# Row maxima over two key blocks from one product with the key difference, a ScalarE relu and a VectorE add-and-max

**Profiler page.** The page is one execution under the profiler, slowest core; times in us unless marked ns, Lnnn a source line. Parts: engine busy times, 40 slices in busy tenths (PEclk is TensorE's granted clock), DMA queues, the critical chain, the costliest instruction groups (busy, mean ns, idle before and its releaser), DMA issues.

```text
span 4666.5 us, 100471 instructions
## 1 busy us (share of the span) xinstructions
PE 4313.2 (92%) x41241; PEld 2925.2 (63%) x41241; DVE 3774.7 (81%) x5349; ACT 2387.9 (51%) x4536; POOL 2319.5 (50%) x2453
## 2 busy tenths in 40 slices
PE   7999999889998999999799999996996999999968
PEld 4666666656554666666556666664664566666644
DVE  6889888757778999999789999996554899999942
ACT  3666666533344555555355656551441555555521
POOL 3888878737673545455435555553002354545520
PEclk8999999979998999999799999996997999999975
DMA  4222322013331111111001111110001011111000
GB/s 97 82 83 76 84 83 81 30 58 122 113 99 53 35 43 35 43 40 38 23 28 38 40 38 41 38 36 16 3 1 35 26 35 43 35 43 41 30 11 8
DMA packets 78147, 221.59 MB, mean 47 GB/s; under 512 B 9016, under 2 KB 14408, under 8 KB 76312
## 3 DMA queue, kind: packets, MB, share of 16 engines
q1 hardware_dynamic: 77688, 215.16, 15.4%
HBM read 158.73 MB, written 50.26 MB: 45 GB/s over the span
## 4 chain that ended last, share of the span: by engine, by line
PE 73%; DVE 14%; POOL 6%; ACT 4%; issue 2%; DMA 0%; SPq 0%; POOLq 0%; ACTq 0%; DVEq 0%
PE ps L158 70%; DVE wst L601 5%; DVE wst L621 2%; POOL wst L386 2%; POOL cx L373 2%; PE ps L498 1%; ACT wst L569 1%; ACT wst L562 1%; DVE xn L147 1%; POOL cx L380 1%; DVE st L138 1%; PE ps L197 1%; PE ps L210 1%; DVE big L978 1%; DVE x L964 1%
## 5 line engine op out<-in xcount | busy, mean ns | idle before, releaser
L569 ACT ACTIVATE wst<-ps 125x448 f32<-125x448 f32 x3072 | 1505.8, 543 | 1200.5 <-PE ps L158 1197.4
L386 POOL TENSOR_TENSOR wst<-wst 125x256 bf16<-125x256 f32 x1536 | 1137.9, 741 | 1348.6 <-ACT wst L569 1302.8
L601 DVE TENSOR_REDUCE wst<-ps 128x2 f32<-128x1000 f32 (+1 forms) x1408 | 1613.8, 1148 | 198.6 <-PE ps L158 195.1
L158 PE MATMUL ps<-big,cx 128*125 128x448 bf16 (+1 forms) x6144 | 1486.4, 360 | 0.0
L621 DVE TENSOR_TENSOR wst<-wst 125x640 bf16<-125x640 f32 x1536 | 1406.1, 916 | 59.3 <-ACT wst L569 58.1
L158 PEld LDWEIGHTS ps<-cx,wst 125*128 125x128 bf16 x23040 | 1106.9, 98 | 379.3 <-issue 51.0
L158 PE MATMUL ps<-cx,wst 125*128 125x65 bf16 (+2 forms) x23040 | 1207.8, 204 | 30.1 <-POOL wst L386 22.1
L158 PE MATMUL ps<-cx,big 128*128 128x500 bf16 (+1 forms) x3584 | 856.5, 337 | 78.0 <-DVE wst L601 61.5
L158 PEld LDWEIGHTS ps<-big,cx 128*125 128x125 bf16 (+1 forms) x6144 | 726.8, 137 | 302.5 <-issue 85.0
L158 PEld LDWEIGHTS ps<-cx,big 128*128 128x128 bf16 x3584 | 226.3, 98 | 460.8 <-DVE wst L601 351.2
L158 PE MATMUL ps<-xT,wa 128*128 128x448 f32 x640 | 299.1, 581 | 1.2 <-ACT wb L255 0.8
(11 more groups left out here) (197 smaller groups left out, 3770.7 us busy)
## 6 DMA issues: line engine op xcount, KB each, us to landing
cx<-ctxN SPq DMA_DIRECT2D x64, 377.9 KB
cTs<-in_ctxT SPq DMA_DIRECT2D x64, 375.0 KB, 5.1
cx<-in_ctxN SPq DMA_DIRECT2D x64, 375.0 KB
cx<-ctxT SPq DMA_DIRECT2D x64, 375.0 KB, 3.4
ctxN<-cx SPq DMA_DIRECT2D x32, 377.9 KB
ynN<-cx SPq DMA_DIRECT2D x32, 377.9 KB
cx<-ynN SPq DMA_DIRECT2D x32, 377.9 KB
ctxT<-cx SPq DMA_DIRECT2D x32, 375.0 KB, 6.8
```

Source lines behind the costliest of these rows:

```text
L158: return t.matmul(o, l, r, start=start, stop=stop, skip_group_check=True)
L386: g.tensor_tensor(pl[r][0:KP, at:], pf[r][0:KP, at:], pf[r][0:KP, at:].bitcast(BF16)[:, 1::2], ALU.subtract).then_inc(s["plp"], 1)
L569: e.activation(pf[T % 3][0:KP, cols], bank(2 + n2 % 3, 448)[0:KP], ACT.Exp, scale=scale).then_inc(s["ev"], 1)
L601: v.tensor_reduce(o, of, AX.X, ALU.max).then_inc(s["red"], 1)
```

**Starting point.**

| | before |
|---|---|
| median of 3 runs | 4666.33 us (4658.75 to 4667.04) |
| profiled execution | 4668.34 us, span 4666.5 us |
| TensorE busy | 4313.2 us, 92% |
| VectorE busy | 3774.7 us, 81% |
| ScalarE busy | 2387.9 us, 51% |
| GpSimd busy | 2319.5 us, 50% |
| chain that ended last | PE 73%, DVE 14%, POOL 6%, ACT 4% |
| mean granted TensorE clock | 0.942 |

**Task.**

```python
qh = (q @ Wq + bq).reshape(B, LQ, HEADS, D_K).transpose(0, 2, 1, 3)
kh = (k @ Wk + bk).reshape(B, LKV, HEADS, D_K).transpose(0, 2, 1, 3)
vh = (v @ Wv + bv).reshape(B, LKV, HEADS, D_K).transpose(0, 2, 1, 3)
scores = jnp.einsum('bhqd,bhkd->bhqk', qh, kh) * scale
attn = jax.nn.softmax(scores, axis=-1)
out = jnp.einsum('bhqk,bhkd->bhqd', attn, vh)
```

**Modification.** Per batch VectorE computes the difference of key blocks 0 and 1 once, as bf16. For each row block TensorE multiplies the queries with that difference and with key block 1 (one unit), ScalarE writes relu of the first product as bf16 to SBUF, and one VectorE instruction adds the second product to it and takes the maximum along the row. Key block 2 is reduced as before, two row blocks in a unit. There are still 21 products and 11 units: seven "first" and four "rest". In each step TensorE's products now stand ahead of the scores, and VectorE's reduction ahead of its subtraction on line 621; ScalarE's relu stands ahead of the exponentials.

```diff
@@ -89,8 +89,10 @@
         pf = [wst[:, HQ * i:HQ * i + HQ] for i in range(3)]
         pl = [wst[:, 2688 + 448 * i:3136 + 448 * i].bitcast(BF16) for i in range(3)]
         raw = [wst[:, 4032 + 903 * i:4935 + 903 * i].rearrange("p (j c) -> p j c", j=NJ) for i in range(2)]
-        mx = [wst[:, 5838 + 21 * i:5859 + 21 * i].rearrange("p (j c) -> p j c", j=NJ) for i in range(2)]
+        mx = [wst[:, 5838 + 14 * i:5852 + 14 * i].rearrange("p (j c) -> p j c", j=NJ) for i in range(2)]
+        half = wst[:, 5872:6122].bitcast(BF16)
         top = [sb(f"top{i}", [128, NJ], BF16) for i in range(2)]
+        diff = sb("diff", [128, 500], BF16)
         rden = [sb(f"rden{i}", [128, NJ]) for i in range(2)]
         xnf = xn[:, :, :].rearrange("c p d -> c (p d)")
         ob = [xnf[:, 1024 * i:1024 * i + 1024].bitcast(BF16).rearrange("c (h q) -> c h q", h=H) for i in range(2)]
...
@@ -277,6 +279,15 @@
         def turns(T):
             k, r = divmod(T + 16, KT)
             return [(k, n) for n in range(11) if n * KT // 11 == r] if 0 <= k < B else []
+
+        def unit(u):
+            a, i = 2 * (u // 3), u % 3
+            if u == 10:
+                return "rest", ((6, 2),)
+            return ("first", ((a, 0), (a, 1))) if i == 0 else ("first", ((a + 1, 0), (a + 1, 1))) if i == 1 else ("rest", ((a, 2), (a + 1, 2)))
+
+        def halves_to(u):
+            return sum(unit(i)[0] == "first" for i in range(u))
 
         def pair_bank(k, u):
             return 2 if k == 0 and u % 2 else 0
@@ -428,14 +439,14 @@
                 q = 11 * (b0 + k) + u
                 w.wait_ge(s["pd"], 64 * ci + 16 * (k // 8 + 1))
                 wait_keys(w, ci, k)
+                w.wait_ge(s["dif"], b0 + k + 1)
                 if k:
                     w.wait_ge(s["red"], q)
                 elif u >= 2:
                     w.wait_ge(s["red"], q - 1)
-                for n in range(2 * u, min(2 * u + 2, 21)):
-                    j, c = divmod(n, 3)
-                    r = mm(t, bank(pair_bank(k, u) + n % 2, 500), Qh[:, k % HB, 128 * j:128 * j + 128], cs[k % 3][:, 500 * c:500 * c + 500],
-                           True, True)
+                for n, (j, c) in enumerate(unit(u)[1]):
+                    r = mm(t, bank(pair_bank(k, u) + n, 500), Qh[:, k % HB, 128 * j:128 * j + 128],
+                           diff[:, :] if c == 0 else cs[k % 3][:, 500 * c:500 * c + 500], True, True)
                 r.then_inc(s["mxm"], 1)
 
             n2 = split = copied = added = 0
@@ -450,6 +461,8 @@
                                    True, True)
                         r.then_inc(s["rw"], 1)
                         n2 += 1
+                for k, u in turns(T):
+                    products(k, u)
                 if 0 <= T < NT:
                     k, i = divmod(T, KT)
                     keys = slice(KP * i, KP * i + KP)
@@ -463,8 +476,6 @@
                         w.wait_ge(s["ev"], evaced_rows(ci, k))
                         mm(t, o, chx[k % 2][:, keys], Ql[0:65, k % HB, cols], False, True).then_inc(s["sc"], 1)
                         n2 += 1
-                for k, u in turns(T):
-                    products(k, u)
                 if 0 <= T - 2 < NT:
                     k, i = divmod(T - 2, KT)
                     r = (T - 2) % 3
@@ -560,6 +571,13 @@
                     if k >= 2:
                         w.wait_ge(s["fp"], 4 * (kb - 1))
                     e.activation(raw[k % 2].rearrange("p j c -> p (j c)"), ps[:, 2620:2620 + 129 * NJ], ACT.Copy).then_inc(s["fc"], 1)
+                for k, u in turns(T):
+                    if unit(u)[0] == "first":
+                        q = 11 * (b0 + k) + u
+                        w.wait_ge(s["mxm"], q + 1)
+                        if q:
+                            w.wait_ge(s["red"], q - (u % 3 == 0))
+                        e.activation(half, bank(pair_bank(k, u), 500), ACT.Relu).then_inc(s["half"], 1)
                 if 0 <= T < NT:
                     for hf in range(2):
                         cols = slice(448 * hf, 448 * hf + 448)
@@ -592,12 +610,18 @@
                                        in1=Qh[0:64, o[0], o[1]], op0=ALU.add, op1=ALU.subtract).then_inc(s["pd"], 1)
 
             def reduce(k, u):
-                to, at = mx[k % 2].rearrange("p j c -> p (j c)"), 512 * pair_bank(k, u)
+                kind, parts = unit(u)
+                j, at, to = parts[0][0], pair_bank(k, u), mx[k % 2]
+                if kind == "first":
+                    w.wait_ge(s["half"], NJ * (b0 + k) + halves_to(u) + 1)
+                    v.tensor_tensor_reduce(out=half, in0=bank(at + 1, 500), in1=half, scale=1.0, scalar=-3.0e38,
+                                           op0=ALU.add, op1=ALU.max, accum_out=to[:, j, 0:1]).then_inc(s["red"], 1)
+                    return
                 w.wait_ge(s["mxm"], 11 * (b0 + k) + u + 1)
-                if u < 10:
-                    o, of = to[:, 2 * u:2 * u + 2], ps[:, at:at + 1024].rearrange("p (n c) -> p n c", n=2)[:, :, 0:500]
+                if len(parts) == 2:
+                    o, of = to[:, j:j + 2, 1], ps[:, 512 * at:512 * at + 1024].rearrange("p (n c) -> p n c", n=2)[:, :, 0:500]
                 else:
-                    o, of = to[:, 20:21], bank(0, 500)
+                    o, of = to[:, j, 1:2], bank(at, 500)
                 v.tensor_reduce(o, of, AX.X, ALU.max).then_inc(s["red"], 1)
 
             w.wait_ge(s["bm"], ci + 1)
@@ -606,6 +630,11 @@
             for h in range(H):
                 split(0, h)
             for T in range(-26, LAST):
+                if (k := due(T, -17)) >= 0:
+                    wait_keys(w, ci, k)
+                    if b0 + k:
+                        w.wait_ge(s["mxm"], 11 * (b0 + k) - 1)
+                    v.tensor_tensor(diff[:, :], cs[k % 3][:, 0:500], cs[k % 3][:, 500:1000], ALU.subtract).then_inc(s["dif"], 1)
                 if (k := due(T, -3)) >= 0:
                     w.wait_ge(s["red"], 11 * (b0 + k + 1))
                     if k >= 2:
@@ -614,14 +643,14 @@
                 if (k := due(T, KT + 2)) >= 0:
                     w.wait_ge(s["fc"], b0 + k + 1)
                     v.reciprocal(rden[k % 2][:, :], raw[k % 2][:, :, C]).then_inc(s["rd"], 1)
+                for k, u in turns(T):
+                    reduce(k, u)
                 if 0 <= T - 1 < NT:
                     r = (T - 1) % 3
                     w.wait_ge(s["ev"], evacuated(ci, T - 1) + 2)
                     to = 128 * JP
                     v.tensor_tensor(pl[r][0:KP, 0:to], pf[r][0:KP, 0:to], pf[r][0:KP, 0:to].bitcast(BF16)[:, 1::2],
                                     ALU.subtract).then_inc(s["pl"], 1)
-                for k, u in turns(T):
-                    reduce(k, u)
                 what, p, k = slot(T)
                 if what == "split":
                     split(p, k)
```

**Predicted.** It took the ring (1.89 us a step), an equally full VectorE and TensorE's extra work as the pace. Of 300 us above 1.89 us a step, a sixth, 50 us, would come back: 4616 us, range 4530 to 4750.

**Outcome.** New time over old: 1.0069, so slower.

The changed kernel takes 4698.97 us (median of 4 runs, 4697.2 to 4700.34) against 4666.51 us (median of 4 runs, 4658.75 to 4667.04): a ratio of 1.0069, 95% interval 1.0057 to 1.0082. It is about 32 us slower, inside the range (4530 to 4750) and on the other side of the forecast (4616, faster).

The account below looks back on a forecast made before the run.

Parts of the forecast that it names:

- the ring: Cross-attention steps: products, their maximum and the next products share two banks; closes in 1.89 us, 1.99 with the relu.
- VectorE is relieved by 3.4 us of 25 a batch: Per batch: seven reductions drop from 1.20 to 0.66 us, less a subtraction of about 0.4 us.
- ScalarE has room: ScalarE gains 7 relus per batch of about 0.58 us each and was said to have room.
- So nothing is won in steps that the ring paces.: Seven of twelve steps: the relu makes them 1.99 us instead of 1.89, so gains come only in the others.
- seven of twelve steps: Cross-attention steps in which the relu stands in the products' dependency loop, 1.99 us instead of 1.89.
- The 90 us: Cost if the longer loop binds everywhere: 0.10 x 7 x 128 us, named only in the case for slower.
- the sentence on the other side: Case for slower: longer loop binds everywhere, relus queue behind evacuations, little queueing to win; about 4790 us; slower 0.35.
- VectorE's queueing on the path, put at 50 us: Steps above 1.89 us: 300 us in all, mostly TensorE's own work; a sixth, 50 us, comes back.
- the step looked at: A cross-attention step with nothing extra: loop closes in 1.89 us, VectorE spends 1.20 and 0.81 us.

**Why the prediction missed.**

The change made the kernel 0.69% slower (ratio 1.0069, interval 1.0057 to 1.0082), about 32 us, where 50 us faster was forecast. The main cause is the relu's place in the serial ring over the two PSUM banks: products, relu on ScalarE, add-and-max on VectorE, next products. With the relu done beside that ring, and the same work on every engine, the kernel took 4601.8 instead of 4699.0 us. Without it the new maths gave 98 us, so the ring took back all of the gain, and the cost of the new program order, 33 us by itself, was left as the loss.

Below, "the attentions" are four stretches of the profiled execution, each from the last projection ahead of the first products to the last value product: 3368 us before, 3410 us after. Each has a lead-in, up to the first scores, and the steps behind it.

Point by point:

- **VectorE is relieved by 3.4 us of 25 a batch, the relu costs it nothing, ScalarE has room.** About right. VectorE's busy time fell by 356 us (2.8 us for each of 128 batches), ScalarE rose from 51% to 60% of the span. The add-and-max took 0.678 us (0.66 was put in), the relu 0.591 (0.58). The key difference took 0.60 us on average with a median of 0.42; 0.4 was put in.
- **The ring of products, relu, add-and-max and next products grows from 1.89 to 1.99 us.** Right: 1.99 us in the trace.
- **"So nothing is won in steps that the ring paces."** This step failed, and it decided the sign. A ring that grows by 0.10 us in seven of twelve steps does not merely win nothing there, it can lose, and the loss was left out of the sum. The 90 us for it stood only in the sentence on the other side. Measured, the relu's dependency costs 97 us. With a relu of 250 columns (0.38 us, the ring at 1.79) the kernel took 4616.9 us: 0.21 us of relu brought 82 us, and in the steps as much as taking the relu out of the ring. So the price in the steps, 81 us, lies between a ring of 1.79 and one of 1.99 us. That 97 is near 90 is partly chance: the 90 were for the 0.10 us from 1.89 to 1.99 alone, which no run measured. If the price were spread evenly, that half would be about 40 us (an estimate from these runs).
- **The lead-in had no term.** There the units of products run back to back, and the ring closes once for each. Of the 42 us that the attentions lost, 18 are in the four lead-ins; with the relu beside the ring 17 of them went.
- **VectorE's queueing on the path, put at 50 us.** The size is near, the reading behind it is not borne out. It was read from the subtraction's mean of 0.916 us against 0.81 us in the step looked at. With VectorE relieved the mean stayed at 0.914 us. In the trace before, the subtraction took 807 ns on average in the 641 cases in which GpSimd ran beside it for less than a fifth of its time, and 978 ns in the 633 cases with four fifths or more: the mean follows GpSimd's work beside it, and is no measure of a queue. With the old maths and the old order, and VectorE's subtraction done on half its columns, the kernel took 4591.3 us, and the attentions were 60 us shorter, for 455 us of work taken off VectorE. But 33 of the 60 us are in the first attention, where TensorE's weight loads had waited 25.3 us for GpSimd's part of the subtraction and then no longer did; the other three gained 8 to 9 us each. In the first attention the changed kernel gained nothing: its steps took 5 us more, and that wait rose to 34.9 us.
- **The new order of products, reduction and subtraction.** The sum had no term for it. With the old maths and the new order alone the kernel took 4700.2 us against 4667.2, that is 33 us more. One more unit of products stands ahead of each attention's first scores (9 us over four). The steps lost 25 us, and the value products' wait for the outputs' evacuation rose from 3.9 to 34.4 us over the kernel. That is of the right size, but which of the two moved pieces, TensorE's or VectorE's, costs the 25 us was not tried.

The steps between the kernels close the account: order alone +33 us (4667.2 to 4700.2); the new maths on top of it with the relu beside the ring, -98 us (to 4601.8); the relu put into the ring, +97 us (to 4699.0). In the attentions alone the same steps are +34, -90 and +97. The -98 is not VectorE's queue alone: without the relu the ring is also shorter than the old one. How it divides between the two was not measured.

The order cannot be called a mistake by itself. With the new maths in the old order the attentions took 55 us more than before, against 42 in the new order. Of the two orders tried the new one suits the new maths better, and each loses.

The trap in the profile before was the busy share. Over the steps of the second attention TensorE was busy for 98.8% before and 98.6% with the relu beside the ring, and yet the same products took 809.5 and 791.2 us at a granted clock of 1.00 in both. The Trainium skill ("Perfetto Trace Analysis", section "Identifying the Most-Contended Engine") says that the share of time with a matmul running is not a good measure of how close a kernel is to its limit, because pipelined matmuls look smaller in the trace than they are, and names the share of the weight loads among the better ones. This case agrees with the first half. The weight loads' share went from 68.4% to 72.8% over the same steps, but it was 71.0% in the changed kernel, which is slower than the one before. So here it did not tell which kernel is faster either, and the times decide.

The durations were sized well. The Trainium skill ("VectorE: DVE Perf Modes", section "The TRN2 errata") has a cycle table by which, as an estimate, 500 columns from PSUM take (120 + 500) / 0.96 GHz = 646 ns on VectorE and (172 + 500) / 1.2 GHz = 560 ns on ScalarE. The trace has 678 and 591 ns, 5 to 6% above, and the measurement decides.

**What to carry to other kernels.**

When work moves to an idle engine, look for the ring of waits that it joins, and add up that ring once around: an engine with room to spare still lengthens it by its whole instruction. A longer ring is a negative term in the sum, for each step that it paces and for the lead-in where it runs back to back, and belongs beside the relief that the change buys. Do not read a queue from a longer mean duration: look at what runs beside the long ones. Price a changed program order as a term of its own, and compare stretches of equal work when the granted clock moves elsewhere.

**What the runs showed of the hardware.**

- The add-and-max with an accumulated output shows as two VectorE instructions: the main one (678 ns) and a DVE_READ_ACCUMULATOR2_ANT of 83 ns, 896 times. The Trainium skill ("VectorE: DVE Perf Modes", section "Two Vector instructions with no wait between them") says that an operation which also writes out its accumulator is two instructions; the trace agrees. In the timeline the next subtraction starts with the read-out (both at 1852.22), so the read-out costs little.
- The stretch after the last attention, 496 matmuls, took 202 us before, 192 after the change and 161 with the new maths in the old order, at mean granted clocks of 0.62, 0.65 and 0.82, and the code there is the same. These 40 us are more than the whole effect measured here.
- GpSimd's bf16 subtraction (line 386 before, 397 after) grew from a mean of 741 to 934 ns though its work is the same. With the order alone and the old maths it had a mean of 923 ns, so most of it comes with the order. The traces show with what it goes: before, 804 of the 1536 ran with less than 0.1 us of VectorE's subtraction beside them and took 613 ns on average, the other 732 took 881 ns. With the order alone 225 took 612 ns and 1311 took 977 ns. The new order brings the two subtractions together. With VectorE's done on half its columns, GpSimd's had a mean of 643 ns.
